# A decoder on one Trainium2 core: the head normalisation of the first pass is moved from the front to the end of the rotation

## The chip, the cores and the metric

The kernel runs on one core of one Trainium2 chip. The metric is the device time of one execution in microseconds (us), as a median of several runs. The engines named below are TensorE (PE, with its weight loads as PEld), VectorE (DVE), ScalarE (ACT), GpSimd (POOL) and SyncE (SP, which issues most transfers).

## The reference, cut to what matters

Two decoder layers work on x of shape (32, 112, 256), with a context of shape (32, 375, 256). The changed step lies in the first attention of layer 0. It has 16 query heads and 4 key heads of 16 values each. Each head of q and k is divided by its root mean square, then rotated by position, and the keys are repeated for four query heads each:

```python
def _rms_norm(x, eps=EPS):
    return x * jax.lax.rsqrt(jnp.mean(jnp.square(x), axis=-1, keepdims=True) + eps)
def _apply_rope(x, cos, sin):
    d = x.shape[-1] // 2
    x1, x2 = (x[..., :d], x[..., d:])
    return jnp.concatenate([x1 * cos - x2 * sin, x2 * cos + x1 * sin], axis=-1).astype(x.dtype)
...
q = _rms_norm(q)
k = _rms_norm(k)
cos, sin = _rope_cos_sin(S, HEAD_DIM)
q = _apply_rope(q, cos, sin)
k = _apply_rope(k, cos, sin)
k = jnp.repeat(k, rep, axis=2)
scores = jnp.einsum('bqhd,bkhd->bhqk', q, k) / np.sqrt(HEAD_DIM).astype(np.float32)
scores = jnp.tanh(scores.astype(jnp.float32) / CAP) * CAP
```

The rotation is linear and the factor is one number for each token and head, so the factor can be applied before or after it. What follows (causal softmax, output projection, a cross attention to the first 112 context rows, a feed-forward layer, the second layer with four experts) is not touched.

## The kernel before, in words

The program has three passes. The first holds the self attention and the cross attention of layer 0, the second the feed-forward layer and the attentions of layer 1, the third the experts. In the first pass the 32 batch items are dealt to four lanes (0 to 3), eight items each, and the lanes run in two pairs, (0, 1) and (2, 3). One round, in which each lane moves on by one item, is the pattern that repeats. Each lane has its own tiles (`QKN`, `SQ`, `R`, `ON`, `rstd` and so on) and its own two PSUM banks.

Nothing is scheduled at run time. For each engine a string of lane numbers (`ORDER["pe1"]`, `ORDER["dve1"]`, `ORDER["act1"]`, `ORDER["pool1"]`) says which lane's next piece comes now; a piece is what stands between two `yield`s in `batch`. An engine works through its string in order, and a piece that waits for a semaphore holds up every piece behind it on that engine.

The pieces around the change, for one item, are these. PE projects q, k and v (L408). ACT squares q and k into `SQ`, copies the raw values to `QKN` and v to `V0` (L549 to L551). DVE sums the squares of each of the 20 heads (L677) and scales the sums (L678). POOL raises the 20 columns to the power -0.5 into `rstd` (L762). DVE then waits for `rstd`, multiplies `QKN` by it (L683), forms the two sine products in `SQ` (L686, L687) and the cosine product in `QKN` (L688), and adds them into `R`, the queries by L689 and the keys, repeated four times, by L690. `chained` makes DVE wait for the completion of the instruction before it goes on. PE transposes the four blocks of `R` (L396), ACT copies the keys out (`KT`, L558), DVE masks the queries into `QM`, shown as QT (L697), and PE forms the scores (L456).

`R` is the upper part of the tile `ON`, and so the trace shows both under the name ON: a group of four L396 transposes is an `R`, a group of two is the attention output `ON` itself. That output comes from L474 on PE (transposes into PSUM) through L707 (reciprocal) and L708 (scaling) on DVE; PE transposes it (L396), ACT copies it to `OT` (L540), and PE projects it (L482).

Of the kernel before, what the change touches and what calls it, by code (L numbers as in the profile page):

```python
# [9 lines left out]
ALU = mybir.AluOpType  # L10
# [3 lines left out]
B, T, D = 32, 112, 256  # L14
LC, KT3, KP = 375, 3, 125
C2 = D // 128
H = 16
# [176 lines left out]
def build(nc, x, ctx, mask, wa, ca, ra, up, we, re_, gb, kc, kb, rtc, out, xmid, lg, mrow, sel, nb=B):  # L194
    with ExitStack() as es:
# [49 lines left out]
        with ExitStack() as phase:  # L245
# [3 lines left out]
            def lanes(name, shape, dt=F32):  # L249
                return [sa(f"{name}{s}", shape, dt) for s in LANES]  # L250
# [22 lines left out]
            st6, mv, var, rstd = (lanes("st6", [T, 6]), lanes("mv", [T, 2]), lanes("var", [T, 20]), lanes("rstd", [T, 20]))  # L273
            SQ, QKN = lanes("SQ", [T, 320]), lanes("QKN", [T, 320])
# [7 lines left out]
            R = [ON[s][:, D:3 * D] for s in LANES]  # L282
# [315 lines left out]
            def _(dve):  # L598
                v = nc.vector
                t = Tally(dve)  # L600
# [46 lines left out]
                def batch(s, rd):  # L647
                    t = Tally(dve)
                    b0, b1 = bank[s]

                    def chained(ins):

                        ins.then_inc(vec_done[s], 1)
                        t.wait(vec_done[s])
# [16 lines left out]
                    for g in range(2):  # L671
# [6 lines left out]
                    v.tensor_scalar(var[s][:, 0:20], var[s][:, 0:20], 1.0 / 16, EPS, ALU.mult, ALU.add).then_inc(var_ready[s], 1)  # L678
                    yield
                    t.wait(sq_ready[s])  # L680
                    t.wait(rstd_ready[s])
                    q3 = QKN[s][:, :].rearrange("p (h d) -> p h d", h=20)
                    chained(v.tensor_tensor(q3, q3, rstd[s][:, 0:20].unsqueeze(2).to_broadcast((T, 20, 16)), ALU.mult))  # L683

                    t3 = SQ[s][:, :].rearrange("p (h d) -> p h d", h=20)
                    v.tensor_tensor(t3[:, :, 0:8], q3[:, :, 8:16], sin[:, 0:8].unsqueeze(1).to_broadcast((T, 20, 8)), ALU.mult)  # L686
                    chained(v.tensor_tensor(t3[:, :, 8:16], q3[:, :, 0:8], sin[:, 8:16].unsqueeze(1).to_broadcast((T, 20, 8)), ALU.mult))  # L687
                    chained(v.tensor_tensor(q3, q3, cos.unsqueeze(1).to_broadcast((T, 20, 16)), ALU.mult))  # L688
                    v.tensor_tensor(R[s][:, 0:D], QKN[s][:, 0:D], SQ[s][:, 0:D], ALU.add)  # L689
                    v.tensor_tensor(R[s][:, D:2 * D].rearrange("p (g r d) -> p g r d", g=4, r=4),  # L690
                                    q3[:, 16:20, :].unsqueeze(2).to_broadcast((T, 4, 4, 16)),
                                    t3[:, 16:20, :].unsqueeze(2).to_broadcast((T, 4, 4, 16)), ALU.add).then_inc(rope_ready[s], 1)
                    yield
                    t.wait(qk_psum[s])
                    t.wait(qk_copied[s])
# [32 lines left out]
                    for g in range(2):  # L728
                        yield
                        t.wait(s_psum[s])  # L730
                        for i in range(2):
                            for n in range(4):
                                h = 4 * i + n
# [10 lines left out]
                    t.wait(y_psum[s])  # L744
                    v.tensor_tensor(X[s][:, :], X[s][:, :], b1[0:T, 0:D], ALU.add).then_inc(xn_ready[s], 1)
                run_order(dve, ORDER["dve1"], batch, quarter, extra=keep())
                for s in LANES:
                    dve.wait_ge(go[s], quarter + 1)
# [27 lines left out]
        with ExitStack() as phase:  # L776
# [27 lines left out]
            st6, mv, var, rstd = lanes("st6", [T, 6]), lanes("mv", [T, 2]), lanes("var", [T, 1]), lanes("rstd", [T, 1])  # L804
# [571 lines left out]
        with ExitStack() as phase:  # L1376
# [40 lines left out]
            st6, mv, var, rstd = lanes("st6", [T, 6]), lanes("mv", [T, 2]), lanes("var", [T, 1]), lanes("rstd", [T, 1])  # L1417
# [521 lines left out]
```

## Time and profile before

| | |
|---|---|
| median of 3 runs | 3395.06 us (3390.43 to 3395.11) |
| profiled execution | 3394.1 us, span of its trace 3392.5 us |
| PE busy over the span | 3061.4 us, 90% |
| DVE busy over the span | 2051.5 us, 60% |
| ACT busy over the span | 1899.9 us, 56% |
| POOL busy over the span | 398.3 us, 12% |
| first pass | from the start to about 920 us |

Times in the trace are microseconds from the start of the span. Busy time is the time in which an engine had an instruction under way; in brackets behind an instruction stand the idle time of its engine just before it and what ended that idle time. The ends of PE's instructions are modelled, so instructions that follow without a pause overlap a little in the trace.

### The profile page before, as it was taken

How to read it: one execution, taken by the hardware profiler on the slowest of the kernel's cores; microseconds unless marked ns; L12 is line 12 of the kernel's file. 1: busy time of each engine (PE TensorE's matmuls, PEld its weight loads, DVE VectorE, ACT ScalarE, POOL GpSimd, SP SyncE). 2: the span in 40 equal slices, each digit the busy share in tenths (PEclk: the TensorE clock that was granted, in tenths of full speed). 3: DMA queues.
4: the chain of work that ended last, by engine and by line, in shares of the span. 5: the costliest groups of instructions: out<-in, count | busy, mean ns of one | idle time of the engine just before them, and what ended most of it. 6: DMA issues, size and time to landing. Idle time of an engine off the chain costs nothing. (4 is left out here: it accounts for less than half of the span.)

```text
span 3392.5 us, 82037 instructions
## 1 busy us (share of the span) xinstructions
PE 3061.4 (90%) x31511; PEld 2440.0 (72%) x31511; DVE 2051.5 (60%) x6892; ACT 1899.9 (56%) x6467; POOL 398.3 (12%) x457
## 2 busy tenths in 40 slices
PE   6999999999797979798979797975999989999997
PEld 5777777777675757575757575754888878878886
DVE  4666667666546464646464646453677766667775
ACT  2665556655544444444545454543677767677775
POOL 2112211122000000010101010100111111111111
PEclk8999999999898989898989898986999999999999
DMA  3000000000110101010101010005011022020100
GB/s 116 16 16 15 12 13 15 16 14 19 33 51 9 33 9 32 9 32 9 33 8 33 8 33 8 10 7 193 18 18 18 16 60 59 17 62 14 18 15 9
DMA packets 63966, 95.74 MB, mean 28 GB/s; under 512 B 7218, under 2 KB 59010, under 8 KB 62034
## 3 DMA queue, kind: packets, MB, share of 16 engines
q1 hardware_dynamic: 55202, 82.74, 7.7%
q0 software_dynamic: 8368, 7.70, 1.9%
q8 instruction: 250, 4.10, 0.5%
q14 instruction: 146, 1.20, 0.1%
HBM read 72.04 MB, written 18.37 MB: 27 GB/s over the span
## 5 line engine op out<-in xcount | busy, mean ns | idle before, releaser
L1551 PE MATMUL bps<-BXT,Bwexp 128*128 128x112 f32 x3072 | 378.6, 280 | 5.1 <-ACT BXT L1681 2.7
L1551 PEld LDWEIGHTS bps<-BXT,Bwexp 128*128 128x128 f32 x3072 | 366.5, 196 | 19.3 <-ACT BXT L1681 6.1
L1664 ACT ACTIVATE BPT<-bps,Blow 112x112 f32<-112x112 f32 x1024 | 350.1, 437 | 15.3 <-DVE Blow L1781 15.3
L1315 DVE CUSTOM_DVE_ANT_0 PON<-pps,PMR 112x375 f32<-112x375 f32 x512 | 251.3, 544 | 136.4 <-PE pps L1055 136.1
L1664 ACT ACTIVATION_READ_ACCUMULATOR BPT<-bps,Blow 112x1 f32 x1024 | 275.5, 290 | 0.0
L1190 ACT ACTIVATE PPT<-pps,mcol 125x896 f32<-125x896 f32 x192 | 183.0, 1004 | 161.1 <-PE pps L1076 161.1
L762 POOL TENSOR_TENSOR rstd<-var,nhalf 112x1 f32<-112x1 f32 (+1 forms) x96 | 154.8, 1615 | 715.3 <-DVE var L659 503.6
L1629 PE MATMUL bps<-Bwexp,BPT 128*112 128x256 f32 x1024 | 238.4, 381 | 0.0
L1349 POOL TENSOR_TENSOR Prstd<-Pvar,nhalf 112x1 f32<-112x1 f32 x128 | 72.7, 568 | 1237.9 <-DVE Pvar L1225 1237.1
L1629 PEld LDWEIGHTS bps<-Bwexp,BPT 128*112 128x112 f32 x1024 | 173.8, 176 | 41.6 <-ACT BPT L1688 4.6
L583 ACT ACTIVATE PT<-PT,low 112x112 f32<-112x112 f32 x512 | 190.8, 377 | 16.1 <-DVE low L737 16.0
L1055 PE MATMUL pps<-PKT,PQM 32*112 32x375 f32 x1024 | 128.4, 572 | 76.2 <-DVE Pmx L1315 67.6
L1688 ACT ACTIVATE BPT<-bps,Bwexp 128x112 f32<-128x112 f32 x512 | 137.8, 428 | 65.4 <-PE bps L1551 65.4
L1830 POOL TENSOR_TENSOR Brstd<-Bvar,nhalf 112x1 f32<-112x1 f32 x128 | 88.4, 691 | 723.6 <-DVE Bvar L1751 723.6
L1780 DVE TENSOR_REDUCE Bmx<-bps 112x8 f32<-112x896 f32 x128 | 138.6, 1083 | 9.4 <-PE bps L1585 9.1
L1785 DVE TENSOR_TENSOR BPT<-BPT,Brec 112x896 f32<-112x896 f32 x128 | 139.8, 1092 | 4.4
L1598 PE MATMUL bps<-const,BPT 112*112 112x112 f32 x1024 | 119.5, 266 | 24.5 <-ACT BPT L1664 19.7
L402 PEld LDWEIGHTS ps<-CT,wa_sb 128*128 128x128 f32 x1024 | 125.2, 196 | 15.8 <-issue 4.7
L1598 PEld LDWEIGHTS bps<-const,BPT 112*112 112x112 f32 x1024 | 104.1, 137 | 41.3 <-issue 31.9
L1670 ACT ACTIVATE BPT<-bps 112x896 f32<-112x896 f32 x128 | 118.0, 950 | 20.2 <-PE bps L1598 19.1
L402 PE MATMUL ps<-CT,wa_sb 128*128 128x112 f32 x1024 | 128.4, 280 | 0.0
L915 PE MATMUL pps<-PXT,Pwa_sb 128*128 128x112 f32 x1024 | 127.5, 278 | 0.0
(306 smaller groups left out, 6927.0 us busy)
## 6 DMA issues: line engine op xcount, KB each, us to landing
Bwexp<-in_we SPq DMA_DIRECT2D x7, 2311.0 KB, 24.0
PCX<-in_ctx SPq DMA_DIRECT2D x24, 375.0 KB
out<-BY POOLq DMA_DIRECT2D x64, 112.0 KB, 3.0
BXIN<-xmid SPq DMA_DIRECT2D x61, 112.0 KB, 2.0
Bwexp<-in_we SPq DMA_DIRECT2D x7, 770.0 KB, 5.5
Brexp<-in_re SPq DMA_DIRECT2D x7, 672.0 KB, 10.7
XIN<-in_x SPq DMA_DIRECT2D x32, 112.0 KB
CX<-in_ctx SPq DMA_DIRECT2D x32, 112.0 KB
```

The source lines that it names most:

```text
L402: m = mm(bk[:, j * T:(j + 1) * T], wt[:, c, m2 * 128:(m2 + 1) * 128], rhs[:, c, :], start=(c == 0), stop=(c == C2 - 1))
L583: m = A(PT[s][:, h, :], PT[s][:, h, :], ACT.Exp, bias=low[s][:, h:h + 1], accum_out=sums[s][:, h:h + 1])
L762: g.tensor_tensor(rstd[s][:, 0:n], var[s][:, 0:n], nhalf[0:T, 0:n], ALU.pow).then_inc(rstd_ready[s], 1)
L1190: A(PT[s][0:KP, k, :, :].rearrange("p (i v) q -> p i (v q)", i=2), PS[s][0:KP, :, 0:QW], ACT.Exp, bias=mcol[:, k, bass.ds(rd + s * quarter ...
L1315: m = v.tensor_tensor_reduce(out=ON[s][0:T, i * LC:(i + 1) * LC], in0=bank[s][i][0:T, 0:LC], in1=MR[s][:, :], scale=1.0, scalar=-3.0e38, o ...
L1551: m = mm(o[:, j * T:(j + 1) * T], wt[:, c, n0 + j * 128:n0 + (j + 1) * 128], rhs[:, c, :], start=(c == 0), stop=(c == 1))
L1598: m = transpose(bank[s][i][0:T, v * T:(v + 1) * T], PT[s][0:T, 8 * c + 4 * i + v, :], ident[0:T, 0:T])
L1629: m = mm(b0[0:T, 0:D], HT[s][:, mt, :], W(s, "l2", FT)[:, mt, :], start=(mt == 0), stop=(mt == FT - 1))
L1664: m = A(PT[s][0:T, h, :], bank[s][i][0:T, v * T:(v + 1) * T], ACT.Exp, scale=0.25, bias=low[s][:, h:h + 1], accum_out=sums[s][:, h:h + 1])
L1688: m = A(HT[s][:, mt, :], bank[s][g][:, j * T:(j + 1) * T], ACT.Relu, bias=wc(s, "b1")[:, mt:mt + 1])
L1780: chained(v.tensor_reduce(mx[s][:, eight], PS[s][0:T, :, 0:QW].rearrange("p i (v k) -> p i v k", v=4), AX_X, ALU.max))
L1785: v.tensor_tensor(PT[s][0:T, eight, :], PT[s][0:T, eight, :], rec[s][:, eight].unsqueeze(2).to_broadcast((T, 8, T)), ALU.mult).then_inc(so ...
```

## The change

The factor is not multiplied into the raw values first. The sine and cosine products are formed from the raw `QKN`, they are added in place for all 20 heads, DVE then waits for `rstd`, and two multiplications write `R`: one for the 16 query heads, one for the 4 key heads with their repetition. The wait for `rstd` stands four instructions later than before. The strings of order of all engines, the pieces, POOL's and ACT's work and the other two passes are unchanged.

```diff
                     t.wait(sq_ready[s])
-                    t.wait(rstd_ready[s])
                     q3 = QKN[s][:, :].rearrange("p (h d) -> p h d", h=20)
-                    chained(v.tensor_tensor(q3, q3, rstd[s][:, 0:20].unsqueeze(2).to_broadcast((T, 20, 16)), ALU.mult))
-
                     t3 = SQ[s][:, :].rearrange("p (h d) -> p h d", h=20)
                     v.tensor_tensor(t3[:, :, 0:8], q3[:, :, 8:16], sin[:, 0:8].unsqueeze(1).to_broadcast((T, 20, 8)), ALU.mult)
                     chained(v.tensor_tensor(t3[:, :, 8:16], q3[:, :, 0:8], sin[:, 8:16].unsqueeze(1).to_broadcast((T, 20, 8)), ALU.mult))
                     chained(v.tensor_tensor(q3, q3, cos.unsqueeze(1).to_broadcast((T, 20, 16)), ALU.mult))
-                    v.tensor_tensor(R[s][:, 0:D], QKN[s][:, 0:D], SQ[s][:, 0:D], ALU.add)
+                    chained(v.tensor_tensor(q3, q3, t3, ALU.add))
+                    t.wait(rstd_ready[s])
+                    v.tensor_tensor(R[s][:, 0:D].rearrange("p (h d) -> p h d", h=H), q3[:, 0:H, :],
+                                    rstd[s][:, 0:H].unsqueeze(2).to_broadcast((T, H, 16)), ALU.mult)
                     v.tensor_tensor(R[s][:, D:2 * D].rearrange("p (g r d) -> p g r d", g=4, r=4),
                                     q3[:, 16:20, :].unsqueeze(2).to_broadcast((T, 4, 4, 16)),
-                                    t3[:, 16:20, :].unsqueeze(2).to_broadcast((T, 4, 4, 16)), ALU.add).then_inc(rope_ready[s], 1)
+                                    rstd[s][:, 16:20].unsqueeze(2).unsqueeze(3).to_broadcast((T, 4, 4, 16)), ALU.mult).then_inc(rope_ready[s], 1)
                     yield
```

## Rows read from the trace of the kernel before

**Rows 1.** Busy time by engine, one round; columns PE, PEld, DVE, ACT, POOL, granted clock, DMA, GB/s:
```profile
416.00:524.00 108.00, 104.85 (x966) 82.35 (x962) 72.22 (x270) 65.39 (x205) 19.41 (x12) 1.00 0.05 14
```

**Rows 2.** Waits of the first pass, 0 to 860 us: total us, times, longest:
```profile
DVE QKN L683 <- POOL rstd L762: 50.8, 30, 3.0
...
PE ps L396 <- DVE ON L708: 9.7, 14, 0.7
```

**Rows 3.** Timeline around two items' rotations: start, us, engine, line, [idle before]:
```profile
405.05 3.12 DVE L703 TENSOR_TENSOR PT<-PT,const 112x896 f32<-112x896 f32 x3
405.22 4.31 POOL L762 TENSOR_TENSOR rstd<-var,nhalf 112x20 f32<-112x20 f32 x1 [5.39 <-DVE var L678]
...
409.63 0.49 DVE L683 TENSOR_TENSOR QKN<-QKN,rstd 112x320 f32<-112x320 f32 x1 [1.47 <-POOL rstd L762]
...
409.95 0.60 PE L474 MATMUL ps<-const,QT 128*112 128x128 f32 x4
...
411.38 0.60 PE L396 MATMUL ps<-const,ON 112*128 112x112 f32 x4
...
411.28 0.42 DVE L689 TENSOR_TENSOR ON<-QKN,SQ 112x256 f32<-112x256 f32 x1
...
411.63 0.42 DVE L690 TENSOR_TENSOR ON<-QKN,SQ 112x256 f32<-112x256 f32 x1
...
412.02 0.36 ACT L558 ACTIVATE KT<-ps 128x224 f32<-128x224 f32 x1
412.25 0.42 DVE L708 TENSOR_TENSOR ON<-ps,rec 112x256 f32<-112x256 f32 x1
...
412.73 0.79 PE L396 MATMUL ps<-const,ON 112*128 112x112 f32 x6 [0.74 <-DVE ON L708]
...
413.56 0.36 ACT L558 ACTIVATE KT<-ps 128x224 f32<-128x224 f32 x1
...
414.02 0.69 DVE L697 TENSOR_TENSOR QT<-ps,hm 128x224 f32<-128x224 f32 x2 [0.75 <-ACT KT L558]
...
415.07 1.02 PE L456 MATMUL ps<-QT,KT 32*112 32x224 f32 x16 [0.24 <-issue]
```

**Rows 4.** DVE groups, 0 to 700 us: line, shapes, count, busy us, mean ns, idle before:
```profile
L683 DVE TENSOR_TENSOR QKN<-QKN,rstd 112x320 f32<-112x320 f32 x25 | 12.3, 492 | 39.8 <-POOL rstd L762 39.8
...
L686 DVE TENSOR_TENSOR SQ<-QKN,const 112x160 f32<-112x160 f32 x25 | 8.1, 325 | 0.9
```

**Rows 5.** Timeline of PE, the transposes of R that follow without a pause:
```profile
478.38 0.60 PE L396 MATMUL ps<-const,ON 112*128 112x112 f32 x4
478.82 0.35 PE L396 MATMUL ps<-const,XN 112*128 112x112 f32 x2
```

**Rows 6.** Timeline of PE, the same pause in its first and its last round:
```profile
194.09 0.79 PE L396 MATMUL ps<-const,ON 112*128 112x112 f32 x6 [0.73 <-DVE ON L708]
...
843.33 0.79 PE L396 MATMUL ps<-const,ON 112*128 112x112 f32 x6 [0.74 <-DVE ON L708]
```

**Rows 7.** Timeline of DVE, the rotations of the other pair of lanes:
```profile
475.58 0.49 DVE L683 TENSOR_TENSOR QKN<-QKN,rstd 112x320 f32<-112x320 f32 x1 [2.96 <-POOL rstd L762]
...
489.29 0.49 DVE L683 TENSOR_TENSOR QKN<-QKN,rstd 112x320 f32<-112x320 f32 x1 [1.07 <-POOL rstd L762]
```

**Rows 8.** Timeline of POOL and DVE, two other powers of 20 columns:
```profile
76.79 3.71 POOL L762 TENSOR_TENSOR rstd<-var,nhalf 112x20 f32<-112x20 f32 x1 [0.85 <-DVE var L678]
...
78.60 0.42 DVE L690 TENSOR_TENSOR ON<-QKN,SQ 112x256 f32<-112x256 f32 x1
...
485.65 3.54 POOL L762 TENSOR_TENSOR rstd<-var,nhalf 112x20 f32<-112x20 f32 x1 [9.67 <-DVE var L678]
```

**Rows 9.** Timeline of PE, the other pause of a round, first and third of three slow ones:
```profile
109.67 1.84 PE L482 MATMUL ps<-wa_sb,OT 128*112 128x256 f32 x4 [0.48 <-ACT OT L540]
...
328.24 1.95 PE L482 MATMUL ps<-wa_sb,OT 128*112 128x256 f32 x4 [0.47 <-ACT OT L540]
```

**Rows 10.** Busy time by engine behind that pause; columns as in rows 1:
```profile
328.00:332.00 4.00, 3.76 (x21) 2.67 (x22) 2.47 (x7) 0.86 (x3) 0.40 (x1) 0.57 0.04 14
```

## The prediction

> **What bounds the kernel now.** I read the page first, for where the first pass lies, then the busy time by engine of one of its rounds. PE is busy 104.85 of 108 us at full granted clock, DVE 72 and ACT 65 [rows 1]. So PE sets the pace, and a change on DVE is worth only what it takes out of the 3 us in which PE stands still. The second view is the list of waits. It has the wait that the diff moves: DVE stood 50.8 us in 30 waits for POOL's `rstd` in front of L683. It also has PE's own pauses, and the one that DVE causes is small: 9.7 us in 14 pauses before L396, all released by L708 [rows 2]. The 50.8 us are therefore not the answer. The question is which PE pause has that wait behind it, and this needs the third view, the timeline of a full round on all engines.
>
> There the round is the same each time: two pauses of PE end with L708, one of 0.74 us and one of 0.65 us (the 9.7 us are seven of each). The reader should follow the first. PE transposes the `R` of one lane (A) at 411.38, and wants next the attention output of a second lane (B). That output is made by L707 and L708. PE finished its source, L474, at 410.55, but in DVE's order L707 stands behind the rotation of a third lane (C). That rotation started late: DVE was done with its three L703 at 408.17 and stood until POOL's power ended at 409.53; L683 ran at 409.63 [rows 3]. So the late `rstd` delays L683, this L690 (end 412.05), this L708 (end 412.67), and this PE (412.73). The pause stands in seven rounds, first at 194 and last at 843 us [rows 3, 6]. In the very first round the power of this place was long done, and there is none.
>
> **The change part by part.** *DVE work.* Six instructions before, six after. Removed: one multiplication of 320 elements and one addition of 256. Added: one addition of 320 and one multiplication of 256. The removed one of 320 with the repeated `rstd` costs 492 ns [rows 4]; an addition of two plain tiles of 320 I bound by that and by the 0.42 us that 256 elements cost. The multiplication of 256 by a number per head is the shape of L708, 0.42 us, as much as the removed addition, L689; the key instruction keeps its shape and becomes a multiplication, 0.42 us as L690 [rows 3]. The sine products, 325 ns each, only move [rows 4]. The sum is 0 to 0.07 us less DVE work per item. The three `chained` waits stay three. So no DVE work is saved; only the wait moves.
>
> *The wait.* Before, the rotation of lane C took 409.63 to 412.05, 2.42 us, and all of it lay behind the wait. After, the two sine products, the cosine product and the addition need no `rstd`. They start at 408.17. From the start of the fifth instruction to the end of the sixth it is 0.77 us (L689's start, 411.28, to L690's end, 412.05), so the fifth comes up at 408.17 + 2.42 - 0.77 = 409.82. The power ends at 409.53, DVE saw it 0.10 us later, and 409.63 is before 409.82. The wait is hidden and the rotation ends at 410.59, 1.46 us earlier [rows 3].
>
> *What is late next.* L707 and L708 took 0.62 us behind L690 (412.05 to 412.67); they now wait for L474's end, 410.55, as much as for DVE, and the output is ready at about 411.3. PE comes for it when the transposes of lane A are issued: four such transposes that are followed without a pause hold PE for 0.44 us [rows 5], so at 411.82. That is 0.5 us of margin, and PE goes on 412.73 - 411.82 = 0.91 us earlier. Behind it stand ACT and DVE. ACT's copies for lane B and C follow its copy for lane A (412.02 to 412.38), which PE sets and which does not move; the second key copy moves from 413.56 to some 412.7, its L697 from 414.02 to 413.15, and L456 by the same 0.86 to 0.91 us [rows 3]. From there on every instruction of the round hangs on PE, POOL or transfers that PE's results start, and moves along.
>
> *The other three items of a round.* Two of them wait 2.96 and 1.07 us [rows 7]. With 1.65 us of work put before the wait (2.42 - 0.77), the 1.07 goes, and 1.3 of the 2.96 stays, now before the fifth instruction. The fourth item's wait is of the size of lane C's: what rows 2 leave for it. But PE takes their `R` later without a pause (in the first at 478.38, while the fifth instruction at 475.58 would bring the end to 476.35 [rows 5, 7]), so they are worth nothing on the path: the cover is the cross attention and projections of the other lanes that PE's order puts first.
>
> *POOL.* Its power is as long as before if DVE's work beside it does not disturb it. Rows bound that: 3.54, 3.71 and 4.31 us for the same 20 columns [rows 3, 8], and the one of 3.71 had a whole rotation, up to an L690 at 78.60, running beside it. Were lane C's power longer by the whole 0.77 us between the ends, the fifth instruction would start at 410.40 and the output be ready at 411.9: most of the gain stays. I take no lengthening.
>
> A row here weighs against a rule that would forbid the gain. Three L703, each with two operands in SBUF, ran without a pause from 405.05 to 408.17 while POOL was in its power from 405.22 to 409.53 [rows 3]. The Trainium skill says in its page SBUF — State Buffer, section "Summary: rules for kernel authors", that a DVE instruction with two SBUF inputs and a GpSimd operation that reads SBUF take a shared port as an exclusive lock, for the whole instruction, so that the second to start fully blocks. By that rule the raw rotation could not start before the power ends, and the sum would be zero; by the rows it starts at once, and the sum is the one below. In this kernel's trace the rule does not hold for the length of a power.
>
> **The sum.** Seven rounds, 0.86 to 0.91 us each: 6.0 to 6.4 us, I take 6.3. The profiled execution took 3394.1 us, 1.0 below the median of the runs. 3394.1 - 6.3 = 3387.8, and from the median 3388.8; I say 3388. That is 0.19%, while about 0.2% (6.8 us) is what a measurement of this kernel can tell from no change.
>
> **The rivals.** *First: POOL and DVE don't overlap.* The raw rotation is held until the power ends, the same six instructions follow, and L690 ends at 412.05 as before: the change does not do what it says, and the time is 3394. For it speaks only that the power's length does vary; against it the three L703. 0.1.
>
> *Second: the pause is refilled.* If ACT's copy for lane B or the second L697 comes later than I place it (they follow the copy of lane A by 0.3 us at best, and each handover costs some 0.1), PE's pause moves from before L396 to before L482 or L456. Half the gain would be left: 3 us, 3391. Against it: L456's pause is 0.24 us now and has the same L697 before it, which moves. 0.15.
>
> *Third, the other side: PE's clock.* After the untouched pause of a round (0.65 us for L708 and 0.47 for ACT's `OT`) the granted clock fell in the first three rounds: 0.57 over 328 to 332, that is most of the time at the lower level of 1.2 GHz, and L482 took 1.84 to 1.95 us [rows 9, 10]. Rounds with it lasted (412.73 - 194.09) / 2 = 109.32 us, rounds without it (843.33 - 412.73) / 4 = 107.65 [rows 3, 6]: 1.67 us a fall. The later rounds had the same two pauses and no fall, so the moment decides, and the change shifts the moments. Four more falls cancel the gain; falls in all eight rounds give 3394.1 - 6.3 + 5 x 1.67 = 3396, and to be slower by over 0.2% they would have to come at the place of lane C too, where PE pauses 0.9 us shortly after and none came: 0.1 for four or more, 0.04 for that much. The other way, no fall at all gives 5 us more: 3383.
>
> **How the numbers follow.** Full gain with the falls about as now: 0.5. Full gain with two or three falls fewer: 0.15, at 3383 to 3385. Half of it: 0.15. No overlap: 0.1. More falls: 0.1. The range that leaves out two in ten runs from 3383 (no falls) to 3395 (no overlap). The likeliest case alone, 3386 to 3391, straddles the bound of 0.2%: I put four tenths of it on the far side. Faster by over 0.2%: 0.5 x 0.4 + 0.15 + 0.05 (a fall fewer in the other cases) = 0.40; slower by over 0.2% 0.04; within 0.56.
>
> **What would show it.** In the profile after: DVE's wait for POOL's `rstd` falls from 50.8 us to about 9 (seven of 1.3), now before the multiplication that writes `R`; PE's waits before L396 for L708 fall from 9.7 to about 4.6, seven of 0.65, all in the second place; DVE's busy time stays within 2 us of 2051.5; a round without a fall lasts 106.75 instead of 107.65 us; the power stays at 3.5 to 4.3 us. Wrong would be: powers lengthened by over 0.8 us or four raw instructions that only start with the power's end (first rival), a pause before L482 or L456 near 414 that has grown by what L396 lost (second), a granted clock that falls in more rounds (third).

## Result and the profile after

The changed kernel takes 3381.14 us (median of 8 runs, 3375.22 to 3386.77) against 3395.09 us for the kernel before in the same comparison. The ratio is 0.9964, with an interval of 0.9952 to 0.9977: 12.2 us less (7.8 to 16.3). The two medians are 13.95 us apart; gains of whole kernels below are taken from the ratios. The forecast was 3388 us with a range from 3383 to 3395. The direction and the mechanism came out, the size did not: about twice as much was gained as the sum held.

The profiled execution after has a span of 3385.2 us, 7.3 less than the one before. Two rows each say in which pass: the second pass begins with L894, the third with L1545 (start of the first to start of the last, behind the colon and the three durations). Before:

```profile
L894 PE MATMUL pps<-const,PXN x192: 257/259/449, 926.1 to 2242.8; 112*128 112x112 f32 x192
...
L1545 PE MATMUL bps<-const,BXIN x128: 257/259/450, 2328.0 to 3329.1; 112*128 112x112 f32 x128
```

After:

```profile
L894 PE MATMUL pps<-const,PXN x192: 257/259/451, 915.4 to 2232.0; 112*128 112x112 f32 x192
...
L1545 PE MATMUL bps<-const,BXIN x128: 257/259/449, 2317.3 to 3320.7; 112*128 112x112 f32 x128
```

In this pair of executions the first pass ends 10.7 us earlier, the second lasts 1401.9 us in both, and the third, to the end of the span, is 3.4 us longer after. No instruction of the second or third pass was changed. In the eight traces of whole kernels of this case the second pass lasts from 1395.0 to 1401.9 us and the third from 1057.6 to 1067.9, so 3.4 us is less than these passes vary by. So 10.7 us of the first pass are to be explained, where 6.3 were forecast.

The timeline after, at the place of [rows 3] (L683 to L686 are now the raw rotation, L688 and L690 the two multiplications by `rstd`):

```profile
399.00 3.12 DVE L703 TENSOR_TENSOR PT<-PT,const 112x896 f32<-112x896 f32 x3
399.17 4.31 POOL L762 TENSOR_TENSOR rstd<-var,nhalf 112x20 f32<-112x20 f32 x1 [5.40 <-DVE var L678]
...
402.04 0.31 DVE L683 TENSOR_TENSOR SQ<-QKN,const 112x160 f32<-112x160 f32 x1
...
403.68 0.42 DVE L688 TENSOR_TENSOR ON<-QKN,rstd 112x256 f32<-112x256 f32 x1
403.90 0.60 PE L474 MATMUL ps<-const,QT 128*112 128x128 f32 x4
...
404.83 0.42 DVE L708 TENSOR_TENSOR ON<-ps,rec 112x256 f32<-112x256 f32 x1
405.33 1.18 PE L396 MATMUL ps<-const,ON 112*128 112x112 f32 x10
...
406.43 1.28 DVE L697 TENSOR_TENSOR QT<-ps,hm 128x224 f32<-128x224 f32 x4 [1.18 <-ACT KT L558]
...
406.79 1.03 PE L482 MATMUL ps<-wa_sb,OT 128*112 128x256 f32 x4
...
408.08 1.03 PE L456 MATMUL ps<-QT,KT 32*112 32x224 f32 x16 [0.27 <-issue]
```

The raw rotation starts behind L703 while POOL is still in its power (until 403.48), L688 follows without a wait, L708 is done at 405.25, and PE's transposes, in two groups with a pause of 0.74 us between them before, are one group of ten. The waits of the first pass, 0 to 860 us, answer to [rows 2]:

```profile
DVE QT L697 <- ACT KT L558: 39.5, 24, 2.3
...
DVE ON L688 <- POOL rstd L762: 11.1, 8, 1.8
...
PE ps L396 <- DVE ON L708: 5.2, 8, 0.7
```

In the kernel before, the first of these waits read:

```profile
DVE QT L697 <- ACT KT L558: 15.8, 23, 0.8
```

Of the 39.7 us that left DVE's wait for `rstd`, 23.7 stand before L697 now, where DVE waits for ACT's key copy, which follows PE. DVE does not set the pace here, and its idle time moved more than it went. PE's waits for L708 have lost the seven of 0.74 us; the eight that are left are of 0.65 us, one more than before because the last round's now falls inside the 860 us. The round, between the pauses at L456:

```profile
194.48 1.02 PE L456 MATMUL ps<-QT,KT 32*112 32x224 f32 x16 [0.27 <-issue]
...
834.89 1.03 PE L456 MATMUL ps<-QT,KT 32*112 32x224 f32 x16 [0.27 <-issue]
```

Six rounds in 640.41 us, 106.74 each, none of them with a clock fall. The rounds without a clock fall lasted 107.65 before [rows 3, 6]: 0.91 to 0.95 us less each. And no fall came behind the other pause, where [rows 9] have two of the three slow L482:

```profile
110.21 1.12 PE L482 MATMUL ps<-wa_sb,OT 128*112 128x256 f32 x4 [0.47 <-ACT OT L540]
```

PE's busy time in a round rose from 104.85 to 105.56 of 108 us [rows 1]:

```profile
416.00:524.00 108.00, 105.56 (x986) 83.06 (x986) 73.02 (x271) 66.27 (x208) 19.39 (x12) 1.00 0.05 14
```

So in this pair of executions the 10.7 us are seven pauses (6.5) and three falls (4.8 at 1.6 us each), less 0.5 us with which the first round happened to start later. Whether the falls belong to the change was for the experiments.

### The profile page after: what moved, and what is told of

The parts are those of the page before. It is cut to its first block and busy times, and to the rows that moved or that the text cites. A ratio compares the mean times of both kernels' runs of the same rounds, so it can differ in the third digit from the quotient of the medians.

```text
span 3385.2 us, 82037 instructions
## 1 busy us (share of the span) xinstructions
PE 3063.6 (90%) x31511; PEld 2443.5 (72%) x31511; DVE 2051.5 (61%) x6892; ACT 1896.9 (56%) x6467; POOL 397.5 (12%) x457
## 6 DMA issues: line engine op xcount, KB each, us to landing
Brexp<-in_re SPq DMA_DIRECT2D x7, 672.0 KB, 10.7
```

## Experiments

**The wait or the arithmetic.** The changed instructions, with the wait back in front:

```diff
+                    t.wait(rstd_ready[s])
                     q3 = QKN[s][:, :].rearrange("p (h d) -> p h d", h=20)
...
                     chained(v.tensor_tensor(q3, q3, t3, ALU.add))
-                    t.wait(rstd_ready[s])
```

> The changed kernel's six DVE instructions, but with the wait for rstd in front of them, where it stood before. Theory (the moved wait is all there is to it): the pause of 0.73 us before L396 in lane 3's transposes is back in seven rounds, DVE's wait for rstd is near 50 us in front of the first sine product, and the time is that of the kernel before, within 3 us. Rival (the new arithmetic itself is quicker, or the clock falls depend on the arithmetic): at least 5 us under the kernel before. Rounds without a fall: 107.65 us by the theory, under 107.2 by the rival.

3384.27 against 3389.99 us, ratio 0.9988 (0.9976 to 1.0). The trace is that of the kernel before, waits and pauses alike:

```profile
DVE SQ L684 <- POOL rstd L762: 50.8, 30, 3.0
...
PE ps L396 <- DVE ON L708: 9.9, 14, 0.9
```

Its rounds last 107.64 us. So the pauses hang on the wait alone. The time does not settle the rest: it is 4.1 us lower by the ratio and 5.7 by the medians, outside the 3 us of the theory, and by the medians as far as the rival's 5. The profiled execution had no clock fall. Each execution has its mean granted clock on record, where 1 is the upper level, 2.4 GHz, all the time: over these 12 it is 0.9537 on average, over the 32 of the kernel before beside them 0.9517. So with the seven pauses still there the clock was higher, and the rival that the falls depend on the arithmetic is not refuted.

**One lane, and the other three.** In the program, lane C of the prediction is lane 1, and lane B, whose attention output PE waits for, is lane 3; the other pauses of a round (0.65 and 0.47 us) stand at lane 1's own attention output. The block is chosen by lane when the program is built:

```diff
+                    if s == 1:
+                        ...  # changed block
+                    else:
+                        ...  # block before
```

> The change in lane 1 alone; lanes 0, 2 and 3 rotate as before, behind their wait. Theory (lane 1's rotation is the one in front of the L708 that PE waits for): the seven pauses of 0.73 us go as in the full change, a round without a fall lasts 106.7 us, and the whole gain is there, 9 to 14 us. Rival (the gain comes from DVE being ahead at all four rotations): a quarter of the gain, 3 us, and rounds of about 107.4.

> The change in lanes 0, 2 and 3, lane 1 as before. Theory: the pauses of 0.73 us stay, rounds last 107.65 us, and the time is that of the kernel before within 3 us. Rival (all four rotations count): three quarters of the gain, 9 us. If the clock falls in the first pass are a matter of the moment only, their number differs from the three of the kernel before without any change of the pauses.

Lane 1 alone: 3378.33 against 3389.99 us, ratio 0.9967 (0.9954 to 0.9980). PE's group of ten is there, and the other lanes (L698) keep most of DVE's wait:

```profile
405.01 1.18 PE L396 MATMUL ps<-const,ON 112*128 112x112 f32 x10
```
```profile
DVE QKN L698 <- POOL rstd L777: 40.6, 23, 3.0
```

Lanes 0, 2 and 3: 3390.91 us, ratio 1.0002 (0.9990 to 1.0014). DVE's wait is much shorter (L689 waits in the changed lanes, L698 in lane 1), and PE's pauses are those of before:

```profile
DVE ON L689 <- POOL rstd L777: 11.0, 8, 1.8
DVE QKN L698 <- POOL rstd L777: 10.2, 7, 1.5
PE ps L396 <- DVE ON L723: 9.7, 14, 0.7
```

This is the clearest pair of the study. The three lanes took 29.6 us out of DVE's waits in front of the rotation or behind it and gained nothing; lane 1 took 10 and gained all. The pair also shows the falls: six in successive rounds in the trace of the three lanes; two in that of lane 1, each of 1.6 us (rounds of 108.26 and 108.30 us against 106.71).

**The power instead of the order.** The kernel before, its second power over one column (the other 19 columns of `rstd` are set to 1 once, so the normalisation is left out for them):

```diff
-                    inverse_root(20)
+                    inverse_root(1)
```

> The first pass alone of the kernel before (second and third pass left out), with POOL's second power taken over one column instead of 20, so that rstd is there early (the other 19 factors are 1: the normalisation is left out for them); DVE's order and its wait in front are as before. Theory (the wait for the power is all that the change removes): the seven pauses go, rounds of 106.7 us, 912 to 917 us as the changed first pass. Rival (the early rotation itself matters, or POOL's shorter use of memory): another 1 us or more under it, or still above 918.

> The first pass alone of the changed kernel (second and third pass left out), and POOL's power over one column, so that no wait for rstd is left at all (19 of 20 factors are 1). Theory: the seven waits of 1.44 us that the change leaves lie in slack; the time is that of the changed first pass, 912 to 917 us. Rival: they cost something, 2 us or more under it.

They take 915.1 and 915.0 us on average, as the changed first pass (914.6, below). With `rstd` early, the order of the two kernels makes no difference that these runs can tell, and the eight waits that the change leaves (six of 1.43 or 1.44 us, one of 1.78, one of 0.65) cost nothing.

**The first pass alone.** The program ends after the first pass and stores its result as the output:

```diff
         base = quarter + 2
+        passes.close()
+        return
...
-    xmid = nc.dram_tensor("xmid", (B, T, D), F32).ap()
+    xmid = out
```

> The first pass alone: the kernel before, ended after its first pass, whose result goes straight to the output; the second and third pass are left out. Some 925 us. With the other passes gone, single executions show what the first pass varies by. Theory: executions lie on steps of about 1.6 us, one for each clock fall after lane 1's two pauses, and their mean is 3 to 5 us above that of the kernel with these pauses filled. Rival (falls are rare in the timed executions): all executions within 1 us, and the kernel with filled pauses is the same.

> The first pass alone, of the changed kernel (second and third pass left out). Theory (seven pauses of 0.95 us and two to three falls fewer): 10 to 11.5 us under the first pass of the kernel before. Rival (the pauses alone; the rest of the 12 us in the whole kernel is scatter of the later passes): 6.7 us under it, 6 to 7.4.

> The first pass alone, with the changed arithmetic and the wait in front (second and third pass left out). Theory: pauses and falls as in the kernel before, the same time within 1 us. Rival (this order of instructions has fewer falls or a gain of its own): 3 us or more under it, as the whole kernel with this edit had 4 us.

> The first pass alone of the kernel before (second and third pass left out), with four matmuls of 256 columns whose results are overwritten, once, in the first round before lane 2's projection: everything after it comes some 1.2 us later. Theory (the moment of each execution decides on its falls, and rounds of 107.65 us take on about three): a spread of several us as without the shift, mean 923 to 926 us. Rival (the falls hang on the place in the program): all executions with the same number of falls, within 1.5 us.

> The first pass alone of the changed kernel (second and third pass left out), with the same four matmuls once in the first round. Theory: about one fall on average, mean 915 to 917 us, 8 to 10 us under the first pass before with the same shift. Rival (pauses alone, falls the same on average): 6.7 us under it.

The shift is four matmuls `mm(b1[0:T, 0:D], ident[:, 0:T], o0[:, 0, :], start=True, stop=True)` once, for lane 2 in the first round. Five executions each, times in us, with the mean granted clock of the executions and the clock falls behind lane 1's pauses in the profiled one (the shifted pair ran on another chip):

| first pass of | mean | lowest to highest | granted clock | falls |
|---|---|---|---|---|
| before | 924.5 | 919.25 to 929.95 | 0.976 to 0.987 | 5 |
| wait in front | 921.6 | 919.52 to 922.51 | 0.983 to 0.987 | 2 |
| before, shifted | 922.7 | 920.74 to 925.44 | 0.982 to 0.987 | 1 |
| after | 914.6 | 912.21 to 916.55 | 0.979 to 0.987 | 1 |
| after, shifted | 915.9 | 913.81 to 917.94 | 0.985 to 0.987 | 0 |

The same kernel varies by up to 10.7 us, and the lowest executions, 919.25 and 912.21, both at a clock of 0.987, are 7.0 apart: the pauses alone. The means are 9.9 apart in the unshifted pair, just under the 10 to 11.5 of the theory, and 6.8 in the shifted one, where the rival (the pauses alone, 6.7) came out and not the theory's 8 to 10. The wait in front is 2.8 us under the first pass before, outside the theory's 1 us and short of the rival's 3. The steps of 1.6 us are not shown by five executions. In the first pass before, the executions that last longest are those at the lowest clock: 929.95 and 927.71 us at 0.976, 920.3 and 919.25 at 0.987. In its trace (the one of 927.71) the granted clock fell in five successive rounds, the last five; two of the slow L482, at 1.85 and 1.83 us where 1.12 is usual, and the one of the changed kernel:

```profile
432.37 1.85 PE L482 MATMUL ps<-wa_sb,OT 128*112 128x256 f32 x4 [0.47 <-ACT OT L540]
...
541.57 1.83 PE L482 MATMUL ps<-wa_sb,OT 128*112 128x256 f32 x4 [0.48 <-ACT OT L540]
```
```profile
536.98 1.92 PE L482 MATMUL ps<-wa_sb,OT 128*112 128x256 f32 x4 [0.48 <-ACT OT L540]
```

The pauses ahead of them are as long as those without a fall. The number of falls differs from execution to execution of one program, as the third rival had it; what decides it is not shown.

**The pauses of lane 1 filled.** Two matmuls whose results are overwritten:

```diff
+                    if s == 1:
+                        mm(b0[0:T, 0:D], ident[:, 0:T], o0[:, 0, :], start=True, stop=True)
                     t.wait(on_ready[s])
                     transposes(b0, ON[s], C2).then_inc(tp_psum[s], 1)
...
+                    if s == 1:
+                        mm(b1[0:T, 0:192], ident[:, 0:T], o0[:, 0, 0:192], start=True, stop=True)
                     t.wait(tp_ready[s])
```

> The kernel before, with two matmuls more on PE per round whose results are overwritten: 256 columns ahead of lane 1's wait for its L708, 192 columns ahead of its wait for the copy to OT, in the pauses of 0.65 and 0.47 us after which the clock fell in three rounds of the kernel before. Theory (falls after these pauses are part of what the changed kernel lost): no fall in the first pass, the first pause (0.73 us) stays, rounds of 107.65 us in all eight, 3 to 5 us under the kernel before. Rival (the falls were chance of the one profiled execution and cost little on average): within 2 us of the kernel before. If the added matmuls don't fit into the pauses, the rounds grow by up to 0.5 us each and the time by 4 us.

> The first pass alone, of the kernel before with the two matmuls that fill lane 1's other pauses (second and third pass left out). Theory: no falls, 3 to 5 us under the first pass of the kernel before, and executions closer together. Rival: the same as the first pass of the kernel before within 1 us, as the whole kernels were.

> The first pass alone of the changed kernel (second and third pass left out), with the two matmuls in lane 1's pauses. Theory: no falls at all, the lowest execution of the changed first pass every time, 912.0 to 914.0 us, mean 1 to 2 us under it. Rival: no difference from the changed first pass, or slower, since the matmuls don't fit.

> The whole changed kernel with the two matmuls in lane 1's pauses, the version that could beat both. Theory: one to two falls fewer than the changed kernel, 1 to 3 us under it, so 13 to 15 us under the kernel before (ratio 0.9955 to 0.9962). Rival: as the changed kernel (0.9964).

The matmuls fit; in the first pass before, filled:

```profile
107.01 0.69 PE L478 MATMUL ps<-wa_sb,const 128*112 128x256 f32 x2
107.73 0.41 PE L396 MATMUL ps<-const,ON 112*128 112x112 f32 x2
108.18 0.41 PE L396 MATMUL ps<-const,XN 112*128 112x112 f32 x2
108.43 0.49 PE L483 MATMUL ps<-wa_sb,const 128*112 128x192 f32 x2
109.07 1.12 PE L486 MATMUL ps<-wa_sb,OT 128*112 128x256 f32 x4
```

None of the four traces has a fall behind these pauses. The first pass before filled takes 920.85 us on average, 919.84 to 921.31, 3.6 less than unfilled and much closer together, all five at a clock of 0.985: the falls are what made it slow and uneven. The changed first pass filled is at 0.985 in all five executions too. The pair without falls is 6.2 us apart (920.85 and 914.63), about what the seven pauses come to. Falls are not all of the scatter, since these five still range from 912.70 to 916.61 us. But the whole kernel filled takes 3390.85 us, ratio 1.0002 (0.9992 to 1.0012), and the changed kernel filled gains nothing in the first pass (914.6 us) and is no quicker whole: 3381.69 against 3389.44 us, ratio 0.9979 (0.9966 to 0.9992). My theory expected 3 to 5 us of the first and 1 to 3 of the others; it fell in three of four. The granted clock of the whole kernel before did rise by the filling, from 0.9517 to 0.9528 on average, and its time did not follow. So I have no version that beats the changed kernel.

**The length of the round.** The changed first pass with two such matmuls in front of lane 3's transposes, where the pause of 0.74 us had been:

> The first pass alone of the changed kernel (second and third pass left out), with two matmuls of 256 columns per round put in front of lane 3's transposes, where the pause of 0.73 us was: results overwritten, the round as long as before, but PE busy there. By the lengths of such matmuls (0.43 us each) a round should last 107.6 us. Theory A (the falls follow the length of the round: at 107.65 and 109.2 us a fall is followed by another, at 106.7 not): falls as in the first pass before, three on average and in rounds that follow each other, 922 to 926 us. Theory B (the falls need the lane-3 pause): falls as in the changed first pass, about one, 919 to 922 us.

921.45 us on average, 918.78 to 923.34, and one fall in the trace, between rounds of 107.55 us. That is nearer to the second theory, but the first passes with the pause lie at 921.6 to 924.5, and the two are not told apart.

**The changed kernel again.**

> The changed kernel itself again, on the chip of this comparison. Theory (seven pauses, 6.7 us, and on average one to three falls fewer): 8 to 11 us under the kernel before, ratio 0.9967 to 0.9976; the 12 us of the first measurement would then lie at the upper end of what its few runs can give. Rival (there is more to it than pauses and falls of the first pass): 12 us or more again, ratio 0.9964 or under, although the first pass alone gained 8 to 10 us.

3380.39 against 3391.80 us, ratio 0.9971 (0.9960 to 0.9982), 9.8 us, with one fall in its trace. The theory's 8 to 11 us came out. The 12.2 us of the first measurement lie above them, and its interval (7.8 to 16.3) holds them.

**Pauses and clock told apart.** The clock on record with each execution allows a split that no single trace does. The 75 executions of the kernel before in the comparisons of the experiments take 3390.0 us on average at a mean clock of 0.9519, the 20 of the changed kernel (first measurement and this one) 3380.6 us at 0.9535. Within each kernel the time falls by 1.7 to 1.8 us for each 0.001 of clock. Two straight lines of one slope put the changed kernel 6.6 us below the one before at the same clock (5.3 to 7.8): the seven pauses. The other 2.9 of the 9.4 us go with the higher clock. This is an estimate, since the clock is the mean over all three passes.

## Why the prediction was right in its mechanism and wrong in its size

*The pause and what stands behind it* held. `rstd`, L683, L690, L708 and PE's transposes are one chain, in seven rounds and through lane 1 alone. The raw rotation took 1.64 us to its fifth instruction (1.65 forecast), the power ended 0.2 us before that instruction, the output was ready (405.25) 0.5 us before PE came for it (405.33, and 0.44 more for lane A's four transposes), and the round is 0.91 to 0.95 us shorter (0.86 to 0.91). Seven of them are 6.4 to 6.65 us, the 6.3 of the sum.

*DVE's work* held: 2051.5 us busy before and after. The addition of two plain tiles of 320 elements, which I had bounded by 424 and 492 ns, takes 492. DVE's remaining wait for `rstd` is 11.1 us in eight (9 forecast), and the run without any wait shows that it is worth nothing.

*POOL* held: the power beside the raw rotation takes 4.31 us as before. The rule of the Trainium skill (SBUF — State Buffer, "Summary: rules for kernel authors") by which, of a DVE instruction with two inputs in SBUF and a GpSimd operation that reads SBUF, the second to start blocks until the first is done, did not show here. L683 ran at 402.04 while the power had 1.4 us to go, as far as the profile's span of a POOL instruction, which is rough, can tell.

*The first and second rival* fell: no raw instruction waits for the power, and neither L456 (0.24, now 0.27 us) nor L482 took over the pause.

*The term of the sum that was mis-sized is the clock falls.* I set them at "as now", a change of nothing, and read "now" from one execution with three. The runs show 2.9 us there by the granted clock, beside 6.6 for the pauses. The traces agree: in 13 of kernels where no pause is filled, those with lane 3's pause have 3, 0, 6, 5, 2 and 1 falls, those without it 0, 2, 1, 2, 1, 0 and 0: 2.8 against 0.9 on average, at 1.6 us each 3.2 us. With 6.65 that is 9.8 us, inside the interval of each of the three whole comparisons that had the gain (12.2, 11.2 and 9.8 us). So it was the other side of the third rival that came. The case "two or three falls fewer" had 0.15 and should have been the likelier one, or the range should have reached some 6 us lower: its lower end was full gain and no fall, counted from medians that hold different numbers of falls. The kernel before itself came out at 3389.0 to 3395.1 us as a median in five comparisons, a spread as large as the forecast gain. So the starting value was off too: I counted down from 3394.1, and the 75 executions average 3390.0, from where the 6.3 us alone give 3383.7.

*What stays open.* The falls are too few to say what their difference hangs on: the means of the first passes put the whole gain at 6.8 and 9.9 us, the whole kernels at 9.8 to 12.2. Sorted by lane 1's instructions instead of lane 3's pause, the 13 traces separate as well: with the new instructions 0, 0, 2, 1, 2, 1, 0 and 0 falls, with the old ones 3, 6, 5, 1 and 2. The two part in three traces only: the pause with the new instructions (wait in front, 0 and 2 falls) and the old instructions without the pause (short power, 2). The mean clock of the whole kernel with the wait in front, 0.9537, is about that of the changed kernel, 0.9535. So it is not shown whether fewer falls come from the lost pause, from the instructions or by chance; filling that pause with other work did not bring them back clearly. Nor do I know why the filled whole kernels kept nothing of what the filled first pass gained.

## What to carry to other kernels

Multiplying by a late factor at the end instead of the beginning is allowed where the work between is linear; here it cost no DVE time and took as much of the wait as that work is long. What it is worth is not the wait (50.8 us here) but the pause of the engine that sets the pace and has this wait behind it (seven of 0.9 us): follow the lane whose piece stands in front of what that engine wants next, and test it with that lane alone. A sum of a few us in a kernel that varies by ten needs the variation as a term of its own, from several executions and from both sides; the granted clock of each execution helps to tell the falls from the rest.

## What the runs showed of the hardware that was not expected

The same pauses of PE, 0.65 and 0.47 us within 1.4 us, let the granted clock fall in some rounds and not in others, from no to six of eight rounds in an execution of the same order of work, at 1.6 us a fall. Where the round was 107.65 us, falls came in successive rounds (two, three, five and six of them, the rounds then 109.2 us and more); where it was 106.7, none followed another directly. In 11 of 18 traces PE also waited once in the first pass, 0.2 to 1.2 us, for SP to release a lane (L338), in kernels of either kind.
